# A uint8 quantized FFN on one core: maxima spread without a diagonal, two groups run plainly, roundings and a clip moved

## The diff under test

- `spread_top` no longer multiplies a stationary matrix of ones with a diagonal matrix that VectorE made of `col`; it multiplies `col`, broadcast over the columns of the stationary matrix, with the identity.
- The last two groups of FFN1 run plainly (22 groups by seven products, eight plain tiles). The multiplication by the scales and the reduction over the 16 tiles are made before the last tile is taken, and the last tile's column is joined by one further operation.
- ScalarE rounds block 0's tiles 1 to 7 for FFN2, and VectorE only tile 0; VectorE clips tiles 1, 2 and 3 each by itself, then 4 and 5, then 6 and 7.
- GpSimd clips the activations of block 4, which VectorE did behind tile 5 of block 1.
- The load of a residual block waits for 40 plain tiles instead of 36.

The core of the diff (declarations of semaphores left out):

```diff
--- before.py
+++ after.py
@@ -159,13 +158,13 @@
         PAIRS = [(2, 2, 3), (4, 0, 1), (6, 2, 3)]
-        GROUPS = FG * len(PAIRS) - 1
+        last_tiles_at = [(n, ft) for f in (2, 1) for ft in (FG - f, FT - f) for n in (NB - 2, NB - 1)]
+        GROUPS = FG * len(PAIRS) - 2
         x_res = pool_r
...
         bias_parts = steps[:, 0, 0:2, :].bitcast(F32).rearrange("p a b -> p (a b)")
-        diag = steps[:, 1, 3, :].bitcast(F32)[:, 0:P]
@@ -245,6 +246,10 @@
+        g = GROUPS
+        last_banks = [R1[g % 3], R2[g % 2], R5[g % 3], R2[(g - 1) % 2], R1[(g - 2) % 3], R5[(g - 2) % 3], R1[g % 3],
+                      R2[g % 2]]
+        last_tiles = [(n, ft, to) for (n, ft), to in zip(last_tiles_at, last_banks)]
         last_pieces = [(j, bank[TJ + j], slice(0, D)) for j in range(TJ - 1)]
@@ -439,6 +444,9 @@
             sum_w(3)
+            pool.wait_ge(act_steps_ready, 4 * KD)
+            at = slice(4 * KD * TB, 5 * KD * TB)
+            pool.tensor_scalar(act_q[:, at], act_i[:, at], 0.0, 255.0, ALU.max, ALU.min).then_inc(act_q_ready, 1)
             pool.wait_ge(act_q_ready, 4)
@@ -547,10 +555,9 @@
-            def spread_top(count):
-                pe.wait_ge(top_ready, count)
-                pe.matmul(XT[0][:, 0:P], ones_col[:, 0:1].to_broadcast([P, P]), diag, start=True, stop=True
+            def spread_top():
+                pe.matmul(XT[0][:, 0:P], col[:, 0:1].to_broadcast([P, P]), ident[:, :], start=True, stop=True
                           ).then_inc(top_spread, 1)
@@ -558,7 +565,8 @@
             keep_warm(4, warm_w1, bank[6])
-            spread_top(1)
+            pe.wait_ge(last_peaked, 1)
+            spread_top()
             keep_warm(5, warm_w1, bank[6])
@@ -673,30 +681,40 @@
             pe.wait_ge(c21_taken, last - 1)
-            plain_tile(NB - 2, FG - 1, R1[GROUPS % 3])
+            plain_tile(*last_tiles[0])
             part4(last - 1)
...
             pe.wait_ge(c11_taken, last)
-            plain_tile(NB - 1, FG - 1, R2[GROUPS % 2])
+            plain_tile(*last_tiles[1])
             part3(last)
             pe.wait_ge(c12_taken, last - 1)
-            plain_tile(NB - 2, FT - 1, R5[GROUPS % 3])
+            plain_tile(*last_tiles[2])
             part4(last)
             pe.wait_ge(c11_taken, last + 1)
-            plain_tile(NB - 1, FT - 1, R2[last % 2])
+            plain_tile(*last_tiles[3])
+            pe.wait_ge(c21_taken, last)
+            plain_tile(*last_tiles[4])
+            pe.wait_ge(c12_taken, last)
+            plain_tile(*last_tiles[5])
+            for i in (6, 7):
+                pe.wait_ge(h_taken, BANKS + 2 * FT + i - 5)
+                plain_tile(*last_tiles[i])
...
             keep_warm(6, w2_t[:, 0, :], R5[0])
-            spread_top(2)
+            pe.wait_ge(top_ready, 1)
+            spread_top()
             keep_warm(5, w2_t[:, 0, :], R5[0])
...
                 for ft in range(FT):
-                    if first and 0 < ft < 4:
-                        pe.wait_ge(first_hid_ready, ft + 2)
+                    if first and ft in (1, 2, 4):
+                        pe.wait_ge(first_hid_ready, (3, 4, None, 5)[ft - 1])
+                    elif first and ft in (3, 6):
+                        pe.wait_ge(hid_ready, 2 + ft // 3)
                     elif not (first and ft == 0) and ft % 4 == 0:
@@ -838,7 +856,13 @@
             act.sem_inc(steps_ready, 1)
-            for q in range(1, FQ):
+            for ft in range(1, 8):
+                ins = act.activation(steps[:, ft // 4, ft % 4, :], hidden[:, ft * TB:(ft + 1) * TB], ACT.Copy,
+                                     scale=s_quant[:, ft:ft + 1])
+                if ft < 4 or ft == 5:
+                    ins.then_inc(first_steps_ready, 1)
+            ins.then_inc(steps_ready, 1)
+            for q in range(2, FQ):
                 quantize_hidden(0, 0, q)
@@ -907,7 +931,8 @@
-            step(dve.memset(ones_col[:, :], 1.0))
+            dve.sem_inc(hid_ready, 2)
+            dve.sem_inc(y_taken, 1)
             step(dve.memset(hmax[:, :], LOWEST))
@@ -972,21 +997,20 @@
-            def scale_of(count, scale, inverse):
-                dve.tensor_scalar(diag, ident[:, :], col[:, 0:1], None, ALU.mult).then_inc(top_ready, 1)
+            def scale_of(count, scale, inverse, ready):
                 dve.wait_ge(top_spread, count)
...
                                        accum_out=scale[:, :]))
-                step(dve.reciprocal(inverse[:, :], scale[:, :]))
+                dve.reciprocal(inverse[:, :], scale[:, :]).then_inc(ready, 1)
+                dve.wait_ge(ready, 1)
...
                               ALU.add, ALU.max, accum_out=col[:, :]).then_inc(last_peaked, 1)
-            dve.wait_ge(last_peaked, 1)
-            scale_of(1, s_in, s_in_inv)
+            scale_of(1, s_in, s_in_inv, s_in_known)
@@ -1038,7 +1062,7 @@
             take_h(0, {5: 2, 13: 3})
-            take_h(1, {5: 4})
+            take_h(1, {})
@@ -1084,14 +1108,12 @@
             last = GROUPS - 1
-            pair = PAIRS[-1]
             dve.wait_ge(c11_taken, GROUPS)
             take12(last - 1)
-            dve.wait_ge(c22_taken, last)
-            take21(last - 1)
-            for i, (slot, ft, y_bank) in enumerate(((pair[1], FG - 1, R1[GROUPS % 3]), (pair[2], FG - 1, R2[GROUPS % 2]),
-                                                    (pair[1], FT - 1, R5[GROUPS % 3]), (pair[2], FT - 1, R2[last % 2]))):
+            for i, (n, ft, y_bank) in enumerate(last_tiles):
                 if i == 1:
+                    dve.wait_ge(c22_taken, last)
+                    take21(last - 1)
                     dve.wait_ge(c21_taken, last)
@@ -1099,22 +1121,23 @@
                     take21(last)
+                if i == 7:
+                    dve.wait_ge(h_taken, BANKS + 2 * FT + 7)
+                    dve.wait_ge(c12_taken, GROUPS)
+                    dve.wait_ge(c21_taken, GROUPS)
+                    step(dve.tensor_tensor(htop[:, :], hmax[:, :], s1[:, :], ALU.mult))
+                    step(dve.tensor_reduce(col[:, :], htop[:, :], AX.X, ALU.max))
                 dve.wait_ge(h_done, 2 * FT + i + 1)
...
                     dve.wait_ge(h_taken, BANKS + 2 * FT + i)
-                take_tile(slot * HB + ft * TB, y_bank, ft, h_taken)
-            for par in range(2):
-                dve.wait_ge(w_turned[par], 16 * NB // 2)
-            dve.wait_ge(h_taken, BANKS + 2 * FT + 4)
-            dve.wait_ge(c12_taken, GROUPS)
-            dve.wait_ge(c21_taken, GROUPS)
+                take_tile((n - SLOTS) * HB + ft * TB, y_bank, ft, h_taken)
+            dve.wait_ge(h_taken, BANKS + 2 * FT + 8)
+            dve.tensor_scalar(col[:, :], hmax[:, FT - 1:FT], s1[:, FT - 1:FT], col[:, 0:1], ALU.mult, ALU.max
+                              ).then_inc(top_ready, 1)
             dve.wait_ge(xs_ready, len(PAIRS))
-            step(dve.tensor_tensor(htop[:, :], hmax[:, :], s1[:, :], ALU.mult))
-            step(dve.tensor_reduce(col[:, :], htop[:, :], AX.X, ALU.max))
-            scale_of(2, s_h, s_h_inv)
-            dve.sem_inc(s_h_ready, 1)
-            dve.sem_inc(hid_ready, 2)
+            scale_of(2, s_h, s_h_inv, s_h_ready)
@@ -1151,15 +1174,24 @@
-            dve.sem_inc(y_taken, 1)
-            for f, cols in [(0, slice(0, HALF)), (0, slice(HALF, TB))] + [(f, slice(0, TB)) for f in range(1, 4)]:
-                step(dve.tensor_scalar(steps[:, 0, f, cols], hidden[:, f * TB + cols.start:f * TB + cols.stop],
-                                       s1[:, f:f + 1], s_h_inv[:, 0:1], ALU.mult, ALU.mult))
-                dve.tensor_scalar(hid_q[0][:, f, cols], steps[:, 0, f, cols], 0.0, 255.0, ALU.max, ALU.min
+            for cols in (slice(0, HALF), slice(HALF, TB)):
+                step(dve.tensor_scalar(steps[:, 0, 0, cols], hidden[:, cols], s1[:, 0:1], s_h_inv[:, 0:1],
+                                       ALU.mult, ALU.mult))
+                dve.tensor_scalar(hid_q[0][:, 0, cols], steps[:, 0, 0, cols], 0.0, 255.0, ALU.max, ALU.min
                                   ).then_inc(first_hid_ready, 1)
-            dve.wait_ge(first_hid_ready, 5)
-            dve.sem_inc(hid_ready, 1)
-            cast_hidden(0, 1, 0)
+            for par in range(2):
+                dve.wait_ge(w_turned[par], 16 * NB // 2)
+            for f in range(1, 4):
+                dve.wait_ge(first_steps_ready, f)
+                dve.tensor_scalar(hid_q[0][:, f, :], steps[:, 0, f, :], 0.0, 255.0, ALU.max, ALU.min
+                                  ).then_inc(first_hid_ready if f < 3 else hid_ready, 1)
+            dve.wait_ge(first_steps_ready, 4)
+            dve.tensor_scalar(hid_q[0][:, 4:6, :], steps[:, 1, 0:2, :], 0.0, 255.0, ALU.max, ALU.min
+                              ).then_inc(first_hid_ready, 1)
+            dve.wait_ge(steps_ready, 2)
+            dve.tensor_scalar(hid_q[0][:, 6:8, :], steps[:, 1, 2:4, :], 0.0, 255.0, ALU.max, ALU.min
+                              ).then_inc(hid_ready, 1)
             dve.wait_ge(ends_landed, 16)
...
```

(5 more changed lines are left out.)

## What the kernel has to compute

```python
def quant_act_uint8(x):                       # one scale for the whole tensor
    s = max(max(x), 1e-8) / 255
    return clip(round(x / s), 0, 255) * s, s
# quant_weight_int8_perchannel: one scale per output row, 127 steps, clip to -128..127
# quant_bias_int32: the bias in units of s_in * s_w, rounded
def quant_linear(x, w, b):
    xq, s_in = quant_act_uint8(x)
    wq, s_w = quant_weight_int8_perchannel(w)
    return einsum('btd,fd->btf', xq, wq) + quant_bias_int32(b, s_in, s_w)

# x (4, 1024, 512), cond (4, 256), W (1536, 512), w1 (2048, 512), w2 (512, 2048), float32
fused = concat([x, mean of x over the sequence, cond, cond])
r = relu(einsum('bld,do->blo', fused, W) + b)
h = relu(quant_linear(r, w1, b1))             # FFN1
out = x + quant_linear(h, w2, b2)             # FFN2
```

## Where the time went without the edit

| what | value |
|---|---|
| time, median of 3 runs | 329.53 us (329.33 to 330.42) |
| the profiled execution | 330.61 us, its span 328.8 us |
| PE busy | 318.3 us (97%), 1508 matmuls |
| DVE busy | 266.8 us (81%) |
| ACT busy | 208.9 us (64%) |
| POOL busy | 76.0 us (23%) |
| granted TensorE clock | 1.00 of full speed |

### Its profile

One profiled execution on the slowest core, in us unless ns is written; L12 is line 12 of the kernel. 1 busy time (PEld: TensorE's weight loads), 2 busy tenths in 40 slices (PEclk: granted clock), 3 DMA queues, 4 the chain that ended last, 5 costly groups with the idle time before them and its releaser, 6 DMA issues. The chain is left out here.

```text
span 328.8 us, 4649 instructions
## 1 busy us (share of the span) xinstructions
PE 318.3 (97%) x1508; PEld 181.8 (55%) x1508; DVE 266.8 (81%) x586; ACT 208.9 (64%) x335; POOL 76.0 (23%) x60
## 2 busy tenths in 40 slices
PE   6999999999999999989999999789999999999996
PEld 6888888888775544344444444334444444444444
DVE  1549988987985899999999998885759577595996
ACT  2423865587386999656666665089875958759700
POOL 1005336643500388993280000000000000000000
PEclk9999999999999999999999999999999999999999
DMA  7959999999973888747770160379953799766316
GB/s 223 272 162 255 231 166 235 251 230 359 282 153 64 81 334 335 291 173 319 324 321 0 36 222 0 127 274 388 429 203 119 275 418 426 286 237 222 143 39 255
DMA packets 49382, 75.27 MB, mean 229 GB/s; under 512 B 19768, under 2 KB 32336, under 8 KB 44624
## 3 DMA queue, kind: packets, MB, share of 16 engines
q1 hardware_dynamic: 49168, 74.72, 72.8%
q10 hardware_dynamic: 192, 0.28, 0.4%
HBM read 45.63 MB, written 25.17 MB: 215 GB/s over the span
## 5 line engine op out<-in xcount | busy, mean ns | idle before, releaser
L833 ACT ACTIVATE steps<-hidden,s_quant 128x512 int16 (+1 forms) x124 | 76.8, 710 | 21.1 <-DVE w_t L1123 11.2
L705 PE MATMUL bank<-w_t 128*128 128x512 f16 x256 | 56.3, 379 | 0.9 <-DVE w_t L1158 0.9
L1027 DVE TENSOR_SCALAR_CACHE_REDUCE hidden<-bank,qb,hmax 128x512 f32<-128x512 f32 x59 | 45.4, 807 | 5.2 <-PE bank L595 4.6
L467 PE MATMUL bank<-x_hi,cw_hi 128*128 128x512 f32 x128 | 48.3, 393 | 0.3 <-ACT x_hi L735 0.3
L467 PE MATMUL bank<-x_lo,cw_hi 128*128 128x512 f32 x128 | 48.5, 390 | 0.0
L467 PE MATMUL bank<-x_hi,cw_lo 128*128 128x512 f32 x128 | 48.4, 389 | 0.0
L1046 DVE CUSTOM_DVE_ANT_0 hidden<-hidden,bank,hmax 128x512 f32<-128x512 f32 x69 | 47.9, 742 | 0.0
L403 POOL TENSOR_TENSOR x_lo<-hidden,x_hi 128x512 fp32r<-128x512 f32 x24 | 30.4, 1300 | 54.1 <-ACT x_hi L735 54.1
L705 PEld LDWEIGHTS bank<-w_t 128*128 128x128 f16 x256 | 24.8, 98 | 31.9 <-DVE w_t L1158 1.5
L705 PE MATMUL bank<-w_t,pool_q 128*128 128x512 f16 x192 | 41.9, 379 | 0.0
L595 PE MATMUL bank<-pool_r,pool_q 128*128 128x512 f16 x152 | 38.2, 379 | 0.0
(11 more groups left out here) (132 smaller groups left out, 421.6 us busy)
## 6 DMA issues: line engine op xcount, KB each, us to landing
hidden_spill<-hidden SPq DMA_DIRECT2D x16, 1024.0 KB, 4.3
hidden<-hidden_spill SPq DMA_DIRECT2D x16, 1024.0 KB, 8.3
pool_r<-in_x_dram SPq DMA_DIRECT2D x8, 1024.0 KB, 5.3
x_in<-in_x_dram SPq DMA_DIRECT2D x28, 256.0 KB, 5.7
pool_q<-in_L_ffn_w_dram SPq DMA_DIRECT2D x7, 1024.0 KB, 9.1
out_dram<-pool_r SPq DMA_DIRECT2D x7, 1024.0 KB, 4.8
pool_r<-in_L_cond_W_dram SPq DMA_DIRECT2D x2, 1024.0 KB, 10.8
x_in<-in_x_dram SPq DMA_DIRECT2D x1, 1024.0 KB, 9.5
```

The costliest lines, as they stand in the source:

```text
L467: return pe.matmul(REL[ot][:, :], w[:, k, ot * P:(ot + 1) * P], v[:, n % 2, k, :], start=(k == 0 and w is cw_hi and v is x_hi), stop=(k == ...
L705: mm = pe.matmul(bank[TJ * par + j][:, :], hid_q[par][:, ft, j * P:(j + 1) * P], w2_t[:, ft, :], start=(ft == 0), stop=(ft == FT - 1))
L833: ins = act.activation(steps[:, q % 2, f, :], hidden[:, bass.ds(slot * HB + ft * TB, TB)], ACT.Copy, scale=s_quant[:, ft:ft + 1])
L1027: dve.tensor_scalar(hidden[:, at:at + TB], y_bank[:, :], qb1[:, ft:ft + 1], hmax[:, ft:ft + 1], ALU.add, ALU.max, accum_out=hmax[:, ft:ft ...
```

## On the chip

The kernel needs nearly the same time, 0.4% less.

| what | before | after |
|---|---|---|
| time, median | 329.41 us (8 runs, 329.20 to 330.48) | 328.25 us (8 runs, 327.45 to 328.89) |
| ratio after/before | | 0.996, 95% interval 0.9946 to 0.9974 |
| the profiled execution, its span | 330.61 us, 328.8 us | 327.45 us, 325.7 us |

The kernel is faster by 0.4%, with an interval of 0.26% to 0.54%. Some executions take 1 to 1.5 us longer than the shortest of their kernel (two of the eight before, the profiled one among them, and four of the eight after), and in the profile before the extra time lies in the first 10 us, where the first x tiles land and are turned. Both profiles are therefore compared from one common row on, the first keep-warm product behind the relation products (103.39 us before, 101.91 us after), and beside a median stands the shortest time of its runs: 329.03 us over all runs of the kernel before, 327.45 us after.

The account below looks back on a forecast made before the run. The prediction took TensorE to bound nearly the whole kernel, stopping only at the two maxima and for 1.19 us at FFN1's groups. Its terms, 0.33 + 0.6 + 0.55 = 1.5 us, led from 329.53 to 328.1 us, range 327.2 to 329.2 us.

Parts of the forecast that it names:

- The first maximum: Before FFN1: without VectorE's 0.28 us diagonal write, TensorE's spreading product starts once the column maximum is known, 0.33 us gained.
- The clip: Start of FFN1's grouped products: taking block 4's clip off VectorE shortens TensorE's 1.19 us stop by 0.6 us.
- GpSimd's price: GpSimd in FFN1: clip estimated at 4.3 us; next pair's sums end at 151.3 us, wanted about 158.6 us, so hidden.
- The way to the other side: GpSimd's clip takes some 12 us or holds VectorE up; second pair's products wait, about 330.8 us; slower by over 0.3%: 0.06.
- The second maximum: Between FFN1 and FFN2: diagonal gone, one small operation instead of two behind the last tile; spread 0.45 us earlier than 212.12 us.
- FFN2: FFN2's first block: TensorE's wait for tiles 4 to 7 disappears, worth 0.5 us; later clips give most of that back.
- the whole transition: From FFN1 through the second maximum into FFN2's first block: 0.55 us gained, earlier spread and tile 4 wait taken together.

## Review

### Why the prediction came out right, and where its steps missed

The change made the kernel 0.4% faster: 328.25 us against 329.41 us, ratio 0.996 (0.9946 to 0.9974); 328.1 us was forecast. The main cause is VectorE's queue at the start of FFN1's seven-product groups: VectorE no longer clips block 4, TensorE's stop of 1.19 us behind it is nearly gone, and the product behind the stop comes 1.17 us earlier, out of 1.62 us in all. With that clip put back on VectorE alone the kernel took 328.65 us, its shortest run 1.17 us above the changed kernel's. The stretches below are counted from one row that both profiles share, the first keep-warm product behind the relation products.

**The first maximum.** The forecast took 0.33 us for the diagonal's write that stood alone between the column maximum and TensorE's spread. Measured 0.32 us, and 0.31 us lost again with the write put back. Its reason for passing this on, that VectorE has no idle time in FFN1's first two blocks, was not quite so: VectorE sat idle 0.45 us before the first tile of block 0 (at 112.52 us of the profile before), which took nothing off the gain.

**The clip.** The forecast said that TensorE's stop would shorten by the 0.6 us that a clip takes of VectorE. The mechanism was right and the term mis-sized: 1.17 us. This clip was not like the others. It started inside one of GpSimd's sums and took 1.27 us where the other three of the kernel took 0.69 us. With the clip on VectorE at a time when GpSimd stood idle, TensorE's product behind the stop came 0.60 us later than in the changed kernel; with the clip in its old place 1.18 us later. Half of the gain is the clip, half is that it met GpSimd. The Trainium skill, page "SBUF — State Buffer", section "Who interferes with whom", says that a tensor_scalar of VectorE in a two-port mode and GpSimd take the same pair of ports for a whole instruction, so that the second to come waits. The traces agree in both orders. Where GpSimd was first, the clip ended 0.54 us after GpSimd's sum did, 1.27 us after its own start, and the next sum took 2.46 us instead of 2.13 us. Where block 2's clip started 0.03 us ahead of GpSimd's operation, the clip took 0.69 us and GpSimd's operation 1.68 us instead of 1.16 us.

**GpSimd's price.** The forecast estimated 4.3 us for the clip on GpSimd and called it hidden, since the next pair's sums ended some 7 us before their use. It took 7.07 us, 3.45 ns per element of a partition against 2.08 ns for its two-input sums, and the next pair's sums ended at 156.36 us, 0.42 us before TensorE's product that uses them. Hidden, but by little. The way to the other side that the forecast named, some 12 us on GpSimd or VectorE held up meanwhile, did not come about: VectorE's tiles took 0.74 and 0.81 us under the clip as outside it. "GPSIMD Engine Reference" of the Trainium skill, section "Engine selection", calls one-input operations on GpSimd roughly line-rate, two-input ones about twice as slow as VectorE; here the one-input clip was the slower of the two on GpSimd and ten times VectorE's 0.69 us. The measurement decides.

**The second maximum.** The forecast had the spread 0.45 us earlier; it came 0.32 us earlier. That VectorE drains last, and that two more plain products of TensorE (0.43 us) therefore cost nothing, was right: with one plain group fewer TensorE was through 0.44 us earlier and the spread came 0.02 us earlier. What brought the spread forward is the diagonal: with it put back, the write and the step behind it took 0.33 us again. Bringing the reduction ahead of the last tile, from which the forecast's other 0.1 us came, brought nothing: VectorE has no pause there in which the two operations could hide (they start at 207.23 and 207.44 us, between tiles at 206.38 and 207.65 us), and the join behind the last tile comes on top with 0.27 us. Another 0.23 us came between spread and first FFN2 product, not forecast. VectorE's idle time before its first rounding went from 0.35 us to none that the profile shows; in the chain of waits of the kernel before three bare semaphore increments (L1116, L1117, L1154) stand there on VectorE's queue, which the change took out of this place. No run put them back alone, so this cause is argued and not shown.

**FFN2.** This is the step that failed. The forecast put 0.5 us on removing TensorE's wait for tile 4 and said that later clips "give most of that back", so that 0.55 us would be left of the whole transition. They gave nearly all of it back: the waits of TensorE's weight loads moved from tile 4 (0.50 us) to tiles 8 and 12 (0.66 and 0.49 us), and from the first FFN2 product to block 1 it took 14.40 us instead of 14.42 us. That block 1 nevertheless starts 0.57 us nearer to the groups' start is luck, 0.32 us of the spread and the 0.23 us that nobody had forecast. The forecast also took TensorE for the only limit of FFN2, and read the profile page's 97% that way. ScalarE and VectorE, waiting for each other, need 13.65 us for a block and TensorE 13.81 us. Three further tiles in ScalarE's queue start that chain 0.8 us later behind the spread, 1.0 us later behind the first FFN2 product. The chain keeps this delay to the end, where VectorE had only 0.66 us to spare (before, its last piece started 1.00 us behind the operation ahead of it, after, 0.34 us). So TensorE's weight loads stop for 0.61 us in its last block, VectorE finishes late, and the gain shrinks by 0.44 us. Of the 0.57 us 0.13 us arrive at the end. With the roundings given back to VectorE alone, the stop in the last block was gone and the span ended 0.59 us earlier, shortest run 326.92 against 327.45 us: ScalarE's roundings, as a part of the change, cost 0.6 us. That it is not VectorE's bias arithmetic was seen by leaving that out, 2.9 us of VectorE's time: the end moved by 0.04 us.

The sum of the rows is 0.32 + 1.17 + 0.57 - 0.44 = 1.62 us, forecast 1.5 us. The agreement is partly luck: a term 0.57 us too small and one 0.42 us too large. That the median came out 0.15 us beside the forecast is luck as well: the medians lie 1.16 us apart, the shortest runs 1.58 us and the rows 1.62 us.

### What to carry to other kernels

An engine busy 97% of the time need not be the only limit: compare the period of the loop that the other engines form (here 13.65 us against 13.81 us), since a chain with that little slack keeps every delay put at its head until the end. Before costing an operation by its usual duration, look at the duration of that very instance and at what the neighbour engine does under it: the one clip that mattered took 1.27 us and not 0.69 us. And an operation moved ahead of the last step of a queue that never pauses isn't hidden: it stands in the same sum, only earlier.

### What the runs showed of the hardware that was not expected

- A clip of VectorE, 128 x 2048, int16 to float16, took 0.69 us alone and 1.27 to 1.28 us where it started 1.4 us into a 2.13 us sum of GpSimd; two of them back to back, with GpSimd idle, took 1.30 us. Where the clip started first, by 0.03 us, GpSimd's 128 x 512 float16 operation took 1.68 us instead of 1.16 us.
- The same clip on GpSimd took 7.07 us, more than three of its two-input float16 operations on 128 x 1024, which took 2.13 us each.
- VectorE once sat idle 0.57 us between two tiles in the kernel with the diagonal put back, where the other groups have 0.20 us, and TensorE stopped for 0.29 us behind it; no row names a cause.
- In the first 10 us the two profiles differ by about as much as the change is worth. TensorE waited 0.74 us for the first x tile in the profile before and 0.33 us in the one after; the four small products behind it then took 1.13 us and 0.75 us, and the common row stood 1.48 us apart. The granted clock is given as 1.00 in both stretches, so the cause stays open.
